# Adding the scaled sums on VectorE, or on TensorE, in the units of a second graph convolution

### Which function is being tuned?

```python
h = maximum(layernorm(x), 0)
for each of two convolutions:
    z   = concat(h[dst], h[src], attr)                # 130 features
    m   = sigmoid(z @ Wf + bf) * softplus(z @ Ws + bs)
    agg = segment_sum(m, dst)                         # into 100,000 rows
    agg = (agg - mean) * rsqrt(var + eps) * gamma + beta
    h   = relu(agg + h)
x = x + h
```

### What was edited?

VectorE's product r_a * scale now signals `r_mul`. After the normalised rows are ready, VectorE waits for both and adds r_a to r_x in place, 128 x 1024; that add signals `r_p`. TensorE waits for `r_p` alone and leaves out the product of the identity with r_a, in both halves.

```diff
                     v.tensor_tensor(out=cols(r_a[b]), in0=cols(r_a[b]),
                                     in1=p_scale.unsqueeze(1).to_broadcast([128, UC, D]),
-                                    op=ALU.mult).then_inc(S["r_p"], 1)
+                                    op=ALU.mult).then_inc(S["r_mul"], 1)
...
                     v.scalar_tensor_tensor(out=cols(r_x[b]), in0=cols(r_x[b]), scalar=0.0,
                                            in1=b8(p_urstd), op0=ALU.max, op1=ALU.mult)\
                         .then_inc(S["r_h"], 1)
+                    dve.wait_ge(S["r_mul"], m + 1)
+                    dve.wait_ge(S["r_h"], m + 1)
+                    v.tensor_tensor(out=r_x[b], in0=r_x[b], in1=r_a[b], op=ALU.add).then_inc(S["r_p"], 1)
...
                         pe.wait_ge(S["r_row"], 1)
                         pe.wait_ge(S["r_p"], m + 1)
-                        pe.wait_ge(S["r_h"], m + 1)
                     wait(pe, S["r_out"], 2 * (m - 1) + q + 1 if past(m, 1) else 0)
                     t_.matmul(bank[:, :], ones3[:, :], t_row[:, 0].rearrange("p c d -> p (c d)"),
                               start=True, stop=False)
-                    t_.matmul(bank[:, :], ident[:, :], r_a[b][:, part], start=False, stop=False)
                     t_.matmul(bank[:, :], ident[:, :], r_x[b][:, part], start=False, stop=True)\
                         .then_inc(S["r_sum"], 1)
```

More of the change, by code:

```diff
@@ L296, in gnn_kernel @@
             bn_ready bn_sum bn_done off_ready
-            r_x0 r_x1 r_a0 r_a1 r_xc r_sq r_ss r_h r_p r_sum r_out r_stored r_row r_step row_step
+            r_x0 r_x1 r_a0 r_a1 r_xc r_sq r_ss r_h r_mul r_p r_sum r_out r_stored r_row r_step row_step
             f_in0 f_in1 f_in2 f_in3 d_first0 d_first1 d_first2 d_first3 f_mul f_p f_sum f_out f_stored0 f_stored1""".split()
```

### What did one profiled run look like?

How to read it: one execution, slowest core, us unless ns; L and a number is a source line. 1 busy time by engine, 2 the same in 40 slices (tenths; PEclk the granted TensorE clock), 3 DMA queues, 4 the chain that set the end, 5 groups by cost and what they waited for, 6 DMA issues and landing times. The chain is left out here.

```text
span 4323.5 us, 51256 instructions
## 1 busy us (share of the span) xinstructions
PE 2935.7 (68%) x14356; PEld 1948.6 (45%) x14356; DVE 2900.9 (67%) x5869; ACT 1514.5 (35%) x2740; POOL 2747.1 (64%) x3105
## 2 busy tenths in 40 slices
PE   5776544444443888888855665555578878877878
PEld 4554322222222666666644444444544444444612
DVE  8887867767763777776655554444267777777477
ACT  3442111111112666666533333333234444444200
POOL 7775878878875333343367777777677777776000
PEclk8777776776766999999965555555777777777877
DMA  4552222222224345334312222222645555565699
GB/s 155 180 178 55 18 18 18 19 18 18 18 18 97 145 172 192 146 152 183 123 36 39 37 37 37 37 37 37 234 128 125 124 136 126 131 168 151 256 418 387
DMA packets 237999, 497.65 MB, mean 115 GB/s; under 512 B 146097, under 2 KB 146609, under 8 KB 204849
## 3 DMA queue, kind: packets, MB, share of 16 engines
q1 hardware_dynamic: 86536, 431.71, 26.3%
q0 software_dynamic: 150528, 64.35, 15.6%
q10 hardware_dynamic: 808, 0.17, 0.0%
HBM read 302.23 MB, written 193.83 MB: 115 GB/s over the span
## 5 line engine op out<-in xcount | busy, mean ns | idle before, releaser
L661 POOL DMA_INDIRECT agg_tab<-v_buf,to_i x392 | 632.2, 1613 | 186.1 <-issue 127.1
L565 POOL DMA_INDIRECT y_tab<-v_buf,to_i x392 | 625.2, 1595 | 196.5 <-issue 136.4
L1425 PE MATMUL bank<-blk,e_buf 128*64 128x512 f32 x784 | 286.8, 897 | 488.0 <-DVE e_buf L851 488.0
L559 POOL DMA_INDIRECT area<-in_x,end_i x392 | 418.0, 1066 | 124.4 <-issue 120.1
L654 POOL DMA_INDIRECT area<-agg_tab,end_i x392 | 388.1, 990 | 121.5 <-issue 114.2
L654 POOL DMA_INDIRECT area<-x_tab,end_i x392 | 380.8, 971 | 129.4 <-issue 115.2
L1387 PE MATMUL bank<-ident,area 128*128 128x128 f32 x2000 | 283.7, 283 | 159.2 <-DVE area L892 131.5
L1425 PEld LDWEIGHTS bank<-blk,e_buf 128*64 128x64 f32 x784 | 86.3, 202 | 654.0 <-issue 596.9
L1528 PE MATMUL bank<-ident,e_buf 128*128 128x128 f32 x392 | 101.9, 410 | 395.8 <-DVE e_buf L1020 272.4
L1395 PE MATMUL bank<-w_blk,area 128*128 128x128 f32 x2400 | 349.1, 289 | 0.0
L1253 ACT ACTIVATE area<-bank,shift,gain_r 128x512 f32<-128x512 f32 x400 | 293.7, 778 | 104.9 <-PE bank L1387 100.0
(11 more groups left out here) (224 smaller groups left out, 6816.1 us busy)
## 6 DMA issues: line engine op xcount, KB each, us to landing
agg_tab<-wide SPq DMA_DIRECT2D x52, 992.0 KB, 11.5
area<-y_tab SPq DMA_DIRECT2D x48, 1024.0 KB, 8.1
y_tab<-wide SPq DMA_DIRECT2D x24, 1024.0 KB
area<-in_x SPq DMA_DIRECT2D x24, 1024.0 KB, 6.2
x_tab<-area SPq DMA_DIRECT2D x24, 1024.0 KB, 4.8
blk<-x_tab SPq DMA_DIRECT2D x48, 512.0 KB, 3.7
blk<-agg_tab SPq DMA_DIRECT2D x48, 512.0 KB
y_tab<-wide SPq DMA_DIRECT2D x48, 512.0 KB, 2.7
```

The lines of the kernel that those rows point to most:

```text
L559: g.indirect_dma_start(out=area[0:P, (2 * t + e) * D:(2 * t + e + 1) * D], out_offset=None, in_=x[0:N, :], in_offset=bass.IndirectOffsetOn ...
L565: g.indirect_dma_start(out=y_tab[:, :], out_offset=bass.IndirectOffsetOnAxis(ap=to_i[:, e, t:t + 1], axis=0), in_=vals[:, t // GT % 2, t % ...
L661: g.indirect_dma_start(out=agg_tab[i][:, :], out_offset=bass.IndirectOffsetOnAxis(ap=to_i[:, 0, t:t + 1], axis=0), in_=vals[:, (i * EG + t ...
L1425: last = t_.matmul(psum[2 + h][e * D:(e + 1) * D, 0:4 * P], hw[:, b, 2 * h + k, 1 - e, :], a_same[h][:, 2 * e + k, :], start=k == 0, stop= ...
```

### What were the times without the change?

| | |
|---|---|
| median of 3 runs | 4327.65 us (4327.43 to 4334.49) |
| profiled execution | 4325.27 us, span 4323.5 us |
| second convolution's edge groups | about 3170 to 4022 us of the span |
| busy from 3300 to 3600 us | TensorE 243.20, VectorE 236.08, ScalarE 134.23, GpSimd 234.39 us |
| granted TensorE clock there | 0.77 |

### What was expected?

A two-group loop through TensorE, ScalarE and VectorE was taken to bound the edge groups: 2.1 us removed, 1.4 added, net 0.35 us a group, 17 us over 49 groups; predicted 4311 us, range 4295 to 4333.

### Faster or slower?

Change in run time: +0.52%.

The changed kernel takes 4350.02 us (median of 5 runs, 4347.34 to 4353.57) beside 4327.43 us for the kernel before in the same session. The ratio is 1.0052, with a 95% interval of 1.0038 to 1.0067: slower by 22.6 us. The profiled execution has a span of 4345.6 us against 4323.5.

What follows compares the result with a forecast made beforehand.

Steps and rivals of the forecast that it cites:

- The loop through TensorE, ScalarE and VectorE: Second convolution's edge groups: no engine alone limits; a loop through three engines spans two groups, with both unit halves inside.
- The added pass: VectorE, second convolution's edge groups: one pass of 128 x 1024, 1.22 us, plus about 0.15 us wait; 1.4 us a loop.
- The removed product: TensorE, both unit halves: 2.00 us plus 1.06 us removed, worth nearer 2.1 us than 3.1 because early work runs slow.
- Net 0.35 us off a group: Second convolution's edge groups: net 0.7 us off two groups, 0.35 us a group, 17 us over 49 groups.
- GpSimd caps the gain: Second convolution: GpSimd is busy or in issue 782 us of 852, so about 30 us is the most to gain.
- The way to the slower side: Edge groups: added 1.4 us counts in each group, clock takes back half the removal; about 4342 us; slower given 0.14.

### Why was the prediction wrong?

**Main cause.** Taking a product out of TensorE lowered the clock that TensorE is granted, and the rest of its work slowed by as much as the product had taken; the added pass on VectorE then counted nearly in full (27.2 us over the edge groups, of 1.34 / 2 x 48 = 32 us). With the product removed and no pass added, the kernel took 4326.97 us beside 4326.09 before, the granted clock fell from 0.77 to 0.60, and TensorE's part of the loop went from 13.51 to 13.83 us. With the same removal and two products of constants in TensorE's idle time, the clock was 0.78 and the kernel took 4298.63 us. The changed kernel itself fell from 4350 to 4334.5 us with that filler. Contention between the pass and GpSimd's scatters was the rival: with the pass's second input in PSUM the scatters went back from 1723 to 1618 ns, and the kernel still took 4349.99 us.

The Trainium skill (TensorE: Matmul & The Clock Gate, Part 1, "What's actually happening") says that the array's clock is gated to one of two levels, 1.2 or 2.4 GHz, by how busy it has been recently. These traces agree: the same pair of instructions takes 2.08 us early in a round, after TensorE has stood idle, and 1.13 us later in it.

Point by point:

- *The loop through TensorE, ScalarE and VectorE spans two groups, and both halves of a unit and the unit on VectorE lie in it.* Right. TensorE's, ScalarE's and VectorE's parts, measured from the trace, sum to 34.03 us before and 35.27 after, about twice the 17.04 and 17.61 us from one edge group to the next.
- *The added pass costs 1.4 us a loop, 1.22 us of it the pass and 0.15 us a wait.* Right: VectorE's part grew by 1.34 us, the pass itself takes 1225 ns, and VectorE was idle 5.1 us before the 49 passes, 0.10 us each.
- *The removed product is worth nearer 2 x 1.06 = 2.1 us than 3.1, as the clock rises some time after TensorE starts again.* This is the step that failed. The removal shortened TensorE's part of the loop by 0.22 us in the changed kernel, and that part grew by 0.32 us when the product alone was removed. The prediction let the clock rise at the same moment as before, so that only the work moved up under the slow clock was lost. But the share of a round at the slow clock itself grew. Of TensorE's 13.5 us in a loop, 6.9 us were at 1.2 GHz before; it was 9.6 of 13.3 us in the changed kernel and 11.3 of 13.8 us with the product alone removed. The second half of a unit, which the prediction took to be at the higher clock, was at the lower one in 16 of 49 units before and in 48 of 49 in either kernel without the product. Longer idling is not needed for it: TensorE's wait for the gathered rows grew from 119.8 to 164.6 us in the stage of the changed kernel, but with the product alone removed it was 110.7 us, and the clock was lower still.
- *Net 0.35 us off a group, 17 us in all.* Wrong by the term above. The sum with the measured terms is -0.22 + 1.34 + 0.11 (front and small waits) = +1.23 us for two groups, 0.62 us a group, or 30 us for 48 steps; the steps between the units themselves show 27.2 us.
- *GpSimd caps the gain at about 30 us.* Consistent, but not isolated: the fastest kernel, with neither add nor product and with filler, was 26.5 us under the kernel before, and GpSimd still waited 31.6 us there.
- *The way to the slower side: the clock takes back half of the removal, and the pass counts in each group; 4342 us.* The 4350 us lie nearer to this than to the forecast, but by other terms. The clock was named, at half its size: it left 0.22 us of the 3.1 us of the two removed products, not half. The pass did not count in each group, but in each second one.

What the added pass costs depends on the clock too. With the pass added and the product kept, the kernel took 4334.96 us, 9 us over the kernel before. With the product gone, the kernel with the pass took 4350.02 us and the one without it 4326.97, 23 us apart. With filler in both, these two took 4334.5 and 4298.63 us, 36 us apart. The last is nearest to the plain sum of 32 us.

What stays open: why the clock is 0.67 with the pass and 0.60 without it, though TensorE idles longer with it. The traces show that it is so, and no run separates it. Nor was the filler put into the kernel before with nothing else changed, so what it would be worth there is not shown.

### What carries over to other kernels?

Where TensorE stands idle in each round of a loop, a product taken out of its busy stretch may not be worth its duration: look at the granted clock of the stretch, and ask whether the clock rises within a round and what the removal does to that moment. Before trading TensorE's work for a pass on another engine, run the removal alone; here it gained nothing, so the added pass had nothing to be paid from. Products that compute nothing, put where TensorE waits anyway, were worth 15 us in the changed kernel and 28 us in the one without product and pass, whose result lacks the scaled sums.

### What did the runs show of the hardware that was not expected?

- A kernel with two products fewer a group had TensorE busy for longer: 498.12 us of 600 against 488.77, at a granted clock of 0.60 against 0.77.
- GpSimd's scatter lasted 1723 ns in the mean in the kernel whose VectorE add has both inputs in SBUF, and 1618 ns in the one whose pass of the same length has one input in PSUM. In the first, the 25 scatters that overlapped the add took 2.09 us in the mean and the other 171 took 1.67; in the second, 25 overlapped the pass and took 1.62. The Trainium skill (SBUF — State Buffer, "SBUF: two separate sides") describes the shared pair of ports as a lock held for the whole instruction. One scatter of the changed kernel agrees roughly: it took 2.29 us, 0.67 us longer than the usual 1.62, with 0.78 us of the add left when it began. In this kernel the 20 us of longer scatters cost no time that can be seen (4350.02 against 4349.99 us).
